# VectorE's order at a row tile's first step: the copy of the transposed probabilities ahead of an older tile's low part

### Which function is being tuned?

```python
nx = _ln(x, ln1_g, ln1_b)
q, k, v = ((nx @ w + b).reshape(b_, s, 8, 32).transpose(0, 2, 1, 3) for ...)
bias = jnp.where(adj_matrix > 0, 0.1 * edge_attr_matrix * adjf, -jnp.inf)[:, None]
scores = jnp.einsum('bhqd,bhkd->bhqk', q, k) / np.sqrt(HD) + bias
attn = jax.nn.softmax(scores, axis=-1)
out = jnp.einsum('bhqk,bhkd->bhqd', attn, v)
x1 = residual + (out @ wo + bo)
n2 = _ln(x1, ln2_g, ln2_b)
mlp = jax.nn.gelu(n2 @ w1 + b1, approximate=False) @ w2 + b2
```

### Which lines change?

In VectorE's loop over the steps, at h = 0 of the tiles 2 to 7, `att_low(g - 2)` is issued after `evacuate(n)` and no longer ahead of it. The last step's `att_low(T - 2)` stays ahead of its copy.

```diff
@@ -1702,11 +1702,11 @@
                 g, h = divmod(n, H)
                 if n + 2 < STEPS:
                     take(n + 2)
-                if g > 1 and h == 0:
-                    att_low(g - 2)
                 if n == LAST:
                     att_low(T - 2)
                 evacuate(n)
+                if g > 1 and h == 0:
+                    att_low(g - 2)
                 if g > 0 and h == 5:
                     average(g - 1)
                 if g > 1 and h == 1:
```

### What did one profiled run look like?

The page is one execution under the profiler, slowest core; times in us unless marked ns, Lnnn a source line. Parts: engine busy times, 40 slices in busy tenths (PEclk is TensorE's granted clock), DMA queues, the critical chain, the costliest instruction groups (busy, mean ns, idle before and its releaser), DMA issues.

```text
span 469.0 us, 9352 instructions; the slowest of 8 cores (466.8 to 469.0 us)
## 1 busy us (share of the span) xinstructions
PE 435.8 (93%) x3600; PEld 374.9 (80%) x3600; DVE 363.1 (77%) x755; ACT 278.2 (59%) x472; POOL 123.6 (26%) x223
## 2 busy tenths in 40 slices
PE   7897999999999999999999999999989999899993
PEld 6685778788788778798989988888877788778882
DVE  5768998998999977966766786577765888757883
ACT  3328899888988887537173653634534645346451
POOL 2120532022022101130002765034450055401554
PEclk9999999999999999999999999999999999999998
DMA  7499410110129311522052305200000000000010
GB/s 201 142 222 203 111 37 11 47 46 3 46 52 245 77 31 39 153 85 89 2 171 88 128 9 73 64 0 1 0 1 0 2 0 1 1 1 3 22 35 34
DMA packets 18828, 29.06 MB, mean 62 GB/s; under 512 B 3544, under 2 KB 13152, under 8 KB 18784
## 3 DMA queue, kind: packets, MB, share of 16 engines
q1 hardware_dynamic: 18768, 28.46, 23.6%
q10 hardware_dynamic: 16, 0.00, 0.0%
HBM read 21.11 MB, written 1.05 MB: 47 GB/s over the span
## 4 chain that ended last, share of the span: by engine, by line
PE 64%; DVE 15%; ACT 10%; DMA 4%; issue 4%; POOL 2%; SPq 0%; DVEq 0%; POOLq 0%; ACTq 0%
PE att_ps_o L465 9%; PE heads_ps_t L1581 7%; PE heads_ps_o L1595 6%; PE att_ps_o L469 4%; PE att_ps_t L455 4%; PE heads_ps_s L1555 4%; DVE heads_score L1669 3%; PE att_ps_s L378 3%; PE att_ps_s L380 3%; PE att_ps_s L379 3%; ACT heads_prob L1492 2%; DMA dir_adj_sb<-adj_turned 2%; DMA proj_w_raw<-L_gnn_wk 1%; DMA q_stack<-mask 1%; ACT heads_probT L1498 1%
## 5 line engine op out<-in xcount | busy, mean ns | idle before, releaser
L1669 DVE CUSTOM_DVE_ANT_0 heads_score<-heads_ps_s,bias_bias 128x1024 f32<-128x1024 f32 x64 | 77.8, 1216 | 9.7 <-PE heads_ps_s L1555 9.7
L1492 ACT ACTIVATE heads_prob<-heads_score,heads_row_min 128x1024 f32<-128x1024 f32 x64 | 73.5, 1149 | 19.4 <-DVE heads_row_min L1669 18.0
L1581 PEld LDWEIGHTS heads_ps_t<-ident,heads_prob 128*128 128x128 f32 x512 | 57.9, 140 | 23.0 <-ACT heads_prob L1492 10.7
L1581 PE MATMUL heads_ps_t<-ident,heads_prob 128*128 128x128 f32 x512 | 68.3, 276 | 7.5 <-ACT heads_probT L1498 2.6
L347 ACT ACTIVATE att_prob_hi<-att_ps_t 128x512 fp32r<-128x512 f32 x48 | 26.1, 596 | 48.8 <-PE att_ps_t L455 48.8
L465 PE MATMUL att_ps_o<-v_both,att_prob_hi 128*128 128x512 f32 x192 | 50.9, 407 | 3.0 <-DVE att_y L564 3.0
L1001 POOL TENSOR_TENSOR bias_bias<-bias_bias,bias_edges 128x1024 f32<-128x1024 f32 x8 | 19.1, 2392 | 110.5 <-DVE bias_bias L987 110.5
L1555 PE MATMUL heads_ps_s<-k_stack,q_stack 96*128 96x512 f32 x128 | 44.9, 433 | 2.5 <-DVE mask L1141 1.6
L1675 DVE COPY heads_probT<-heads_ps_t 128x512 f32<-128x512 f32 x64 | 43.9, 687 | 0.3 <-PE heads_ps_t L1581 0.2
L465 PEld LDWEIGHTS att_ps_o<-v_both,att_prob_hi 128*128 128x128 f32 x192 | 34.3, 189 | 10.8 <-DVE att_y L564 3.9
L1498 ACT ACTIVATE heads_probT<-heads_ps_t 128x512 f32<-128x512 f32 x64 | 37.4, 584 | 3.3 <-PE heads_ps_t L1581 3.2
(11 more groups left out here) (320 smaller groups left out, 1055.4 us busy)
## 6 DMA issues: line engine op xcount, KB each, us to landing
bias_bias<-adj SPq DMA_DIRECT2D x8, 512.0 KB, 4.1
mask<-adj SPq DMA_DIRECT2D x4, 1024.0 KB, 6.2
dir_adj_sb<-adj_turned SPq DMA_DIRECT2D x8, 512.0 KB, 3.8
k_stack<-mask SPq DMA_DIRECT2D x12, 256.0 KB, 5.7
q_stack<-mask SPq DMA_DIRECT2D x6, 384.0 KB, 7.4
mask<-L_gnn_w SPq DMA_DIRECT2D x2, 1024.0 KB, 10.1
x_a<-x SPq DMA_DIRECT2D x4, 256.0 KB, 4.9
out<-x_a SPq DMA_DIRECT2D x8, 128.0 KB, 1.9
```

The lines of the kernel that those rows point to most:

```text
L1492: act.activation(prob[n % 2][:], score[n % 3][:], ACT.Exp, bias=row_min[n % 3][:], scale=-1.0, accum_out=sums[g % 3][:, h:h + 1]).then_inc ...
L1581: mm = pe.transpose(bank("turn", n, k)[:, c * P:(c + 1) * P], prob[n % 2][:, at:at + P], ident[:])
L1669: dve.tensor_tensor_reduce(score[n % 3][:], ps_s[n % 2][:], bias.bias[g % 2][:], 1.0, 3.0e38, ALU.add, ALU.min, row_min[n % 3][:]).then_in ...
```

### How fast was the old version?

| | |
|---|---|
| time, median of 3 | 471.41 us |
| the profiled execution's own time | 470.73 us |
| its span, slowest core | 469.0 us |
| span of the other cores | 466.8 to 468.9 us |
| granted TensorE clock, all cores | 0.993 to 0.999 |
| TensorE matmul busy | 435.8 us (93%) |
| VectorE busy | 363.1 us (77%) |
| ScalarE busy | 278.2 us (59%) |
| the heads' transposes, first and last start | 39.9 and 175.1 us |
| chain that ended last, by engine | TensorE 64%, VectorE 15%, ScalarE 10% |

### What was expected?

It took the chain of waits through low part, transposes, projection and scores as the bound, without slack. Six delays of 0.60 us, 3.6 us, on 471.4 gave 475.0 us, 8 times in 10 between 473.4 and 476.1.

### What happened to the run time?

Slower: a run takes 0.74% more time than it did.

The kernel after takes 475.03 us (median of 4, 474.55 to 475.94), the kernel before beside it 471.49 us (470.88 to 472.82). The ratio is 1.0074, 95% interval 1.0047 to 1.0100: slower by 3.5 us.

A forecast was written before the change was run, and what follows sets the result against it.

The forecast's parts named there:

- Who waits for the low part: Tiles 2 to 7: transposes of step 8g+1 wait for the low part's bank, TensorE idle 0.40 us each, 2.5 us in all.
- The price of one swap: At a tile's first step, the low part and the transposes of step 8g+1 come one VectorE copy slot later, 0.60 us.
- Six times, and no slack: Tiles 2 to 7: each pays 0.60 us, with no slack found in the chain of waits to swallow it.
- The last two tiles: VectorE has more to do there and the chain runs through it; if they swallow part, the time is nearer 474 us.
- The shift reaches the end: The end of the heads sets the start of the MLP, so the heads' delay reaches the kernel's end.
- The sum of 3.6 us: Tiles 2 to 7: six delays of 0.60 us, added to 471.4 us, give 475.0 us.
- The copy has no such reader: Copy of the transposed probabilities' second half: its bank is wanted only by step 8g+2, about 2 us later.
- The strongest way to the other side: Earlier copy removes TensorE waits, low part's delay is caught up within 3 us: about 470.8 us; chance of faster 0.03.

### Why was the prediction right, and in one step wrong?

The main cause of the 3.5 us: in six row tiles the first half of TensorE's transposes in the tile's second step (8g+1, for row tile g and one step a head) goes into the PSUM bank from which VectorE computes an older output's low part, and VectorE now reads that bank one copy later. These six waits were 2.5 us before and are 6.1 us after, 3.6 us more, and TensorE's own work is unchanged (435.8 and 436.0 us busy).

- *Who waits for the low part.* The prediction said: the transposes of step 8g+1, because of the bank and not because of the data. Right. With the new order kept and the ring changed so that this bank goes to the older output's own projection, the kernel took 470.9 us and not 475.0, ratio 0.9975 (0.9962 to 0.9988) to the kernel before. A cost that came from VectorE's order as such, or from the projection getting the low part late, would have stayed.
- *The price of one swap*, forecast as the copy's slot on VectorE, 0.60 us. Right: TensorE's wait went from 0.40 to 1.00 us, and the tiles follow each other at 17.74 us where it was 17.13.
- *Six times, and no slack.* Right. With the swap in three of the six tiles the kernel took 473.1 us against 472.0 for the kernel before beside it, and its heads 1.80 us more, half of 3.54; the swapped tiles were 17.74 us apart and the others 17.13. The last two tiles, where the prediction thought that a part might be swallowed, swallowed next to nothing: the distance of the last one grew by 0.54 us, from 17.65 to 18.19.
- *The shift reaches the end.* Right: 3.54 us in the heads' stretch on core 0, 3.5 us in the time. The sum of 3.6 us gave 475.0 us; measured were 475.03. That they meet within 0.1 us is luck, since the four runs lie between 474.55 and 475.94 us.
- *The copy has no such reader; its bank is wanted only by step 8g+2, about 2 us later.* Wrong. The bank goes to the projection in step 8g+1, three uses on in the ring, and the reserve was 0.23 us, not 2. With the copy alone put 1.1 us later, and the low part where it was, the kernel took 478.3 us, ratio 1.0126 (1.0102 to 1.0151), and TensorE sat 0.68 us idle ahead of that projection. The step did not enter the sum, since the change makes the copy earlier and not later; for that later copy the same reasoning had given 470.5 to 473 us, at least 5 us too little.
- *The strongest way to the other side*, the earlier copy removing waits: it brings nothing here, as the copy's reader, the projection, stands behind the transposes that wait for the low part. It does bring something once they don't: with the older output's bank given to its projection, the new order is 0.30 us a tile faster than the old one (16.93 against 17.23 us).

The waits for the low part show which bank it was, but the reader of the copy could have been had from the list of slots alone: it was looked up for one of the two operations and assumed for the other.

### What carries over to other kernels?

When two operations on one engine are swapped, look up for both of them who takes their buffer next, in the order in which the ring hands it out, and how much reserve that reader has; the data's own consumer may be later or earlier than the buffer's. Put the operation with the earlier reader first, and price the swap as the slot of what now stands ahead of it, less its reader's reserve, times the places. An order that is worse in one ring can be better in another: an old result whose late reading blocks unrelated work is better given a buffer whose next user needs that result anyway. The Trainium skill, "Perfetto Trace Analysis", section "Matmuls", advises to rotate independent matmul groups through different PSUM banks so that evacuation overlaps the next group. All kernels here rotate three banks, so no run shows what that is worth by itself. What the runs show is that the order of the rotation and the order of reading belong together: the other rotation with the old reading order cost 0.10 us a tile (17.13 to 17.23), the new reading order with the old rotation 0.6 us (17.74), and both together won 0.20 us (16.93).

### What was not expected?

An operation that no group of waits names among those that matter can still be close to the edge. Before, TensorE waited for VectorE's copy of the probabilities at one place only in the heads (its matmuls 0.2 us, its weight loads 0.4 us), and none of the six places of the change was among them. Yet with the copy 1.13 us late at these places, each tile took 0.93 us more: all but 0.2 us of the delay. A list of waits shows what came last, not by how little the others came before it.
